# Cross-attention on one core: two maximum runs share a slot of two banks and one reduction

**Trace summary.** The page is one execution under the profiler, slowest core; times in us unless marked ns, Lnnn a source line. Parts: engine busy times, 40 slices in busy tenths (PEclk is TensorE's granted clock), DMA queues, the critical chain, the costliest instruction groups (busy, mean ns, idle before and its releaser), DMA issues. The chain is left out here.

```text
span 2377.8 us, 41667 instructions
## 1 busy us (share of the span) xinstructions
PE 2207.3 (93%) x12994; PEld 1244.6 (52%) x12994; DVE 1748.9 (74%) x3521; ACT 1283.8 (54%) x2343; POOL 424.6 (18%) x406
## 2 busy tenths in 40 slices
PE   6888999999999779999988889999999999689999
PEld 5742333333333368899987733333333332478888
DVE  6787888787887254788887789887888884555444
ACT  4416777676777532323325407776777778333332
POOL 2340000000000012566662230000000000023322
PEclk9978999999999889999998969999999999899999
DMA  5592443434350300112104682344444530200001
GB/s 173 208 223 36 65 61 54 57 56 58 55 72 7 103 24 22 63 36 71 58 1 159 198 172 38 50 64 55 61 55 60 66 49 16 54 27 15 25 14 36
DMA packets 106576, 161.56 MB, mean 68 GB/s; under 512 B 30912, under 2 KB 75568, under 8 KB 105368
## 3 DMA queue, kind: packets, MB, share of 16 engines
q1 hardware_dynamic: 102816, 146.32, 31.6%
q0 software_dynamic: 3584, 13.12, 1.6%
HBM read 112.32 MB, written 46.80 MB: 67 GB/s over the span
## 5 line engine op out<-in xcount | busy, mean ns | idle before, releaser
L809 DVE TENSOR_REDUCE a_part_max<-a_run 128x1 f32<-128x401 f32 (+1 forms) x2048 | 1026.5, 567 | 169.4 <-PE a_run L666 166.7
L783 ACT ACTIVATE a_prob<-a_score 128x512 f32<-128x512 f32 (+1 forms) x1664 | 893.6, 598 | 294.5 <-PE a_score L708 286.2
L666 PE MATMUL a_run<-a_kst,a_qst 96*128 96x401 bf16 (+1 forms) x2048 | 646.8, 351 | 10.4 <-DVE a_att L823 5.0
L708 PE MATMUL a_score<-a_qst,a_kst 98*128 98x512 bf16 (+1 forms) x1664 | 625.1, 385 | 25.5 <-ACT a_prob L783 10.2
L666 PEld LDWEIGHTS a_run<-a_kst,a_qst 96*128 96x128 bf16 x2048 | 198.9, 99 | 519.0 <-DVE a_part_max L809 348.4
L690 PE MATMUL a_o_ps<-a_prob,a_va 128*17 128x512 f32 (+1 forms) x3328 | 444.8, 604 | 5.5 <-ACT a_o_sb L770 4.2
L708 PEld LDWEIGHTS a_score<-a_qst,a_kst 98*128 98x128 bf16 (+1 forms) x1664 | 163.8, 100 | 207.6 <-ACT a_prob L783 70.5
L607 POOL TENSOR_TENSOR a_max_cols<-a_neg_max,a_zero 128x16 bf16<-128x16 f32 x32 | 7.1, 222 | 1155.2 <-DVE a_neg_max L814 1155.2
L1310 ACT ACTIVATE e_hidden<-e_hpre,e_b1c 128x512 f32<-128x512 f32 x64 | 44.0, 719 | 192.3 <-DVE e_hpre L1364 190.1
L1565 DVE TENSOR_TENSOR golden_hidden<-golden_sg,golden_ups 128x512 f32<-128x512 f32 x64 | 43.9, 688 | 127.6 <-PE golden_ups L136 84.1
L690 PEld LDWEIGHTS a_o_ps<-a_prob,a_va 128*17 128x17 f32 (+1 forms) x3328 | 57.5, 95 | 143.3 <-ACT a_prob L783 113.8
(11 more groups left out here) (208 smaller groups left out, 2447.9 us busy)
## 6 DMA issues: line engine op xcount, KB each, us to landing
a_kst<-kparts SPq DMA_DIRECT2D x192, 200.1 KB, 7.8
kparts<-p_parts SPq DMA_DIRECT2D x48, 400.2 KB, 3.7
vals<-p_vst SPq DMA_DIRECT2D x8, 1768.0 KB, 8.9
a_va<-vals SPq DMA_DIRECT2D x32, 442.0 KB, 11.0
cx<-in_ctx POOLq DMA_DIRECT2D x8, 1536.0 KB, 11.1
a_qst<-qparts SPq DMA_DIRECT2D x192, 64.0 KB, 8.1
e_srow<-score_rows SPq DMA_DIRECT2D x8, 1024.0 KB, 7.7
qparts<-p_parts SPq DMA_DIRECT2D x48, 128.0 KB, 2.5
```

Source lines behind the costliest of these rows:

```text
L666: nc.tensor.matmul(run[a][:, 0:kn], qst[r][0:STACK, j, t * P:(t + 1) * P], kst[r][0:STACK, j, k0:k0 + kn], start=True, stop=True).then_inc ...
L708: nc.tensor.matmul(score[(r + n) % NS][0:kn, :], kst[r][:, j, k0:k0 + kn], qst[r][:, j, :], start=True, stop=True).then_inc(s_ready, 1)
L783: nc.scalar.activation(prob[(t % 2 if t < KT - 1 else 2) * G + j][0:kn, :], score[(r + t * G + j) % NS][0:kn, :], ACT.Exp, scale=SCALE).th ...
L809: nc.vector.reduce_max(part_max[r][:, n // NRUN, a:a + 1], run[a][:, 0:RUNS[a][1]], AX_X).then_inc(run_free, 1)
```

**Timings so far.**

| what | before |
|---|---|
| time, median of 3 runs | 2374.68 us (2367.52 to 2384.25) |
| span of the profiled execution | 2377.8 us |
| TensorE matmul busy | 2207.3 us, 93% |
| VectorE busy | 1748.9 us, 74% |
| ScalarE busy | 1283.8 us, 54% |
| mean granted TensorE clock (1.0 is full speed) | 0.950 |
| run reductions (L809) | 2048, 1026.5 us busy, 567 ns each |
| run matmuls (L666) | 2048, 646.8 us busy, 351 ns each |
| score matmuls (L708) | 1664, 625.1 us busy, 385 ns each |
| weighing matmuls (L690) | 3328 records, 444.8 us busy |

**Reference program.**

```python
Q = _split(q @ Wq.T, 16); K = _split(k @ Wq.T, 16); V = _split(v @ Wq.T, 16)
scores = jnp.einsum('bhqd,bhkd->bhqk', Q, K) / jnp.sqrt(d_k)
attn = jax.nn.softmax(scores, axis=-1)      # subtracts the row's maximum, then exp and sum
out = jnp.einsum('bhqk,bhkd->bhqd', attn, V)
x = x + merged_heads(out) @ Wo.T
```

**Modification.** The four stretches of a row are taken two by two. PSUM for runs becomes two slots of two neighbouring banks, instead of four slots of one bank. TensorE issues the two matmuls of a slot behind one wait, with one signal after the second; one VectorE instruction reduces both banks over two axes. The last stretch starts earlier so that all four are 401 keys long, and overlaps the third. A unit has 32 such pairs; LEAD, EARLY and NORM_AT count pairs. The bank that the output is transposed into is the first of slot 1.

```diff
@@ -9,6 +9,7 @@
 ALU = mybir.AluOpType
 ACT = mybir.ActivationFunctionType
 AX_X = mybir.AxisListType.X
+AX_XY = mybir.AxisListType.XY
 
 P = 128
 B, S, D = 4, 512, 256
@@ -42,8 +43,10 @@
 SHIFT = 2
 
 CUT = -(-NKEY // len(KCH))
-RUNS = [(k0, min(CUT, NKEY - k0)) for k0 in range(0, NKEY, CUT)]
-NRUN = len(RUNS)
+RUNS = [min(k0, NKEY - CUT) for k0 in range(0, NKEY, CUT)]
+NRS = 2
+WIDE = 2
+NRUN = len(RUNS) // WIDE
 MAXES = TT * G * NRUN
 SLOTS = KT * G
 RING = 3
@@ -567,9 +570,9 @@
                 rsum = sb(st, n_("rsum"), [P, TT, G])
                 att = [sb(st, n_(f"att{k}"), [P, TT, G, HD]) for k in range(RING)]
                 score = [ps(st, n_(f"score{k}"), [P, BANK]) for k in range(NS)]
-                run = [ps(st, n_(f"run{k}"), [P, BANK]) for k in range(NRUN)]
+                run = [ps(st, n_(f"run{k}"), [P, WIDE, BANK]) for k in range(NRS)]
                 o_ps = ps(st, n_("o_ps"), [P, BANK])
-                turn = run[TURN_RUN][:]
+                turn = run[TURN_RUN][:, 0, :]
                 rowb = [score[k][:].bitcast(BF16) for k in range(NS)]
 
                 ones_set = sem(n_("ones_set"))
@@ -581,11 +584,11 @@
                 o_free, o_turned = sem(n_("o_free")), sem(n_("o_turned"))
                 nstep, att_ready = sem(n_("nstep")), sem(n_("att_ready"))
                 att_out = [sem(n_(f"att_out{k}")) for k in range(RING)]
-                LEAD = 18
-                EARLY = 8
-                NORM_AT = 27
+                LEAD = 10
+                EARLY = 4
+                NORM_AT = 13
                 TURN_AT = 10
-                assert (LEAD + NORM_AT) % NRUN == TURN_RUN and SLOTS % NS == 1
+                assert (LEAD + NORM_AT) % NRS == TURN_RUN and SLOTS % NS == 1
                 LOOPS = (NU - 1) // RING
                 assert LOOPS * RING == NU - 1
 
@@ -662,9 +665,11 @@
 
                             t, j, a = n // (G * NRUN), n // NRUN % G, n % NRUN
                             pe.wait_ge(run_free, v * MAXES + n + 1)
-                            k0, kn = RUNS[a]
-                            nc.tensor.matmul(run[a][:, 0:kn], qst[r][0:STACK, j, t * P:(t + 1) * P],
-                                             kst[r][0:STACK, j, k0:k0 + kn], start=True, stop=True).then_inc(run_ready, 1)
+                            for w in range(WIDE):
+                                k0 = RUNS[a * WIDE + w]
+                                last = nc.tensor.matmul(run[n % NRS][:, w, 0:CUT], qst[r][0:STACK, j, t * P:(t + 1) * P],
+                                                        kst[r][0:STACK, j, k0:k0 + CUT], start=True, stop=True)
+                            last.then_inc(run_ready, 1)
 
                         def turn_max(v, bank):
 
@@ -729,7 +734,7 @@
                                         if done == NORM_AT and behind:
                                             turn_out(u - 1, (u + 1) * MAXES + LEAD + NORM_AT + 1)
                                     if not runs and n == NORM_AT:
-                                        turn_out(u - 1, NU * MAXES + NRUN)
+                                        turn_out(u - 1, NU * MAXES + NRS)
 
                         pe.sem_inc(pv_done, 3)
                         pe.wait_ge(loaded[0], LOADS)
@@ -752,7 +757,7 @@
                         pe.wait_ge(exp_done, NU * SLOTS + NS)
                         weigh(NU - 1, (NU - 1) % RING, KT - 1)
                         pe.wait_ge(att_ready, NU - 1)
-                        turn_out(NU - 1, NU * MAXES + NRUN)
+                        turn_out(NU - 1, NU * MAXES + NRS)
 
                     @block.scalar
                     def _(act):
@@ -806,10 +811,10 @@
                         def maximum(v, r, n):
                             a = n % NRUN
                             dve.wait_ge(run_ready, v * MAXES + n + 1)
-                            nc.vector.reduce_max(part_max[r][:, n // NRUN, a:a + 1], run[a][:, 0:RUNS[a][1]], AX_X
+                            nc.vector.reduce_max(part_max[r][:, n // NRUN, a:a + 1], run[n % NRS][:, :, 0:CUT], AX_XY
                                                  ).then_inc(run_free, 1)
                             if n + 1 == MAXES:
-                                dve.wait_ge(run_free, (v + 1) * MAXES + NRUN)
+                                dve.wait_ge(run_free, (v + 1) * MAXES + NRS)
                                 dve.wait_ge(cols_ready, v + 1)
                                 nc.vector.tensor_reduce(neg_max[:].rearrange("p t j -> p (t j)"), part_max[r][:], AX_X, ALU.max,
                                                         negate=True).then_inc(max_ready, 1)
@@ -824,7 +829,7 @@
                                                     rsum[:].rearrange("p t (j o) -> p t j o", o=1).to_broadcast([P, TT, G, HD]),
                                                     ALU.mult).then_inc(att_ready, 1)
 
-                        dve.sem_inc(run_free, NRUN)
+                        dve.sem_inc(run_free, NRS)
                         for r in range(RING):
                             dve.sem_inc(att_out[r], 16)
                         nc.vector.memset(o_ps[:], 0.0).then_inc(o_free, 1)
```

**Predicted.** The prediction took TensorE to bound attention, now waiting for VectorE to return slots: 2374.7 + 49 (waits) + 10 (transposition) - 4 (openings), about 2430 us. It forecast 2428 us, between 2395 and 2455.

**Outcome.** The kernel now needs 2.4% more time.

The changed kernel takes 2433.34 us (median; 2431.36 to 2434.31), the kernel before, on the same chip, 2376.99 us. The ratio is 1.0235, with a 95% interval of 1.0209 to 1.0262: slower by 56 us. The forecast was 2428 us.

What follows compares the result with a forecast made beforehand.

Steps and rivals of the forecast that it cites:

- The limit is TensorE, so a cheaper reduction pays nothing.: Steady part of attention: TensorE sets the pace and its matmuls stay; VectorE's saving, two reductions in about 1.0 us, only lengthens its idle time.
- The third pair between two weighings waits 0.26 us: Steady part: the slot returns after 1.61 us, TensorE has 1.35 us of work, so it waits 0.26 us every eight slots.
- 6.4 such waits in a unit, 49 us.: Attention: 0.26 us waits, 6.4 in a unit's 51 score slots, over some 29.5 units with runs, cost 49 us.
- The transposition of the output waits for the reduction of the pair before the last one: Output transposition: the needed reduction ends 0.67 us after TensorE arrives; the division's 0.32 us wait goes; net 0.35 us, 10 us.
- The opening of each attention, where VectorE is busy nearly all the time, gives back 4 us.: Opening of each attention: VectorE busy 31.29 of 32 us; 36 pairs, each perhaps 0.05 us shorter, save about 4 us in two layers.
- The sum.: Whole kernel: 2374.7 us before, plus 49 for slot waits, plus 10 at the transposition, minus 4 in the openings, about 2430 us.

**Why the prediction was right, and where it was not.**

The main cause of the 56 us is that TensorE, which sets the pace of attention, now waits for VectorE to return a slot. Two whole slots of two banks give less look-ahead than four banks handed over one by one. With the two slots and the order of the matmuls kept, but each bank reduced and released by itself, the kernel took 2394.1 us instead of 2433.3, and the period of eight score slots fell from 5.90 to 5.64 us, that of the kernel before. That is 39 us; some 20 us above the kernel before stayed.

- **The limit is TensorE, so a cheaper reduction pays nothing.** Right. VectorE's busy time fell by 64 us and the time rose. With the reductions split in two again under one signal, it rose further, to 2449.6 us: VectorE's time counts, but through the slot's return, not through its share of the span.
- **The third pair between two weighings waits 0.26 us: the slot is back after 1.61 us, TensorE's own work is 1.35 us.** Right in mechanism and size: the scores ahead of the pair are through at about 585.53 us and the pair starts at 585.79. Two runs confirm the balance from either side. With each reduction shortened by 0.27 us (it leaves out keys, and nothing else is touched) the kernel took 2381.1 us with no wait in the period. With the pair issued one score later the period fell to 5.73 us, though the time only to 2414.8 us, as two other places got longer.
- **6.4 such waits in a unit, 49 us.** A little too many. Taken from one weighing to the next, a unit has five tiles that carry the whole wait (3.25 us instead of 2.99 in the kernel with banks released singly), 1.3 us. In the sixth, where the maxima are turned, the wait adds less than 0.1 us: 6.20 us stand against 6.12 with banks released singly, where TensorE waits for ScalarE instead. That is 1.4 us in a unit, some 41 us for 29.5 units. The kernel before takes 5.95 us there; the 0.17 us from 5.95 to 6.12, 5 us in all, come with the pairs even without the wait, and the prediction had no term for them.
- **The transposition of the output waits for the reduction of the pair before the last one; net 0.35 us, 10 us in all.** Right, and a little small. The wait is 0.68 us against 0.67 forecast, and the 0.32 us that TensorE waited for the division before is gone. Towards the end of an attention the stretch costs 1.24 us over the tile's 2.65 after the change, and 0.74 over two tiles' 5.64 before: 0.5 us more. In the units of the loop it is 1.18 against 0.74 to 0.85, so that the mean is about 0.4 us, some 12 us in all. Across the runs it follows the reduction: at the end of an attention the tile takes 3.62 us with the short reduction, 3.78 with banks released singly, 3.89 in the changed kernel, 3.95 with two reductions under one signal.
- **The opening of each attention, where VectorE is busy nearly all the time, gives back 4 us.** Wrong. From the first reduction's start to the last one's end, the 64 runs of the first unit took 30.82 us before (147.25 to 178.07) and 32 pairs take 30.93 us after (150.00 to 180.93). The step that failed is that VectorE alone sets that stretch's pace. The granted clock there is 0.50 (1.2 GHz), and the two runs of a pair start 0.31 us apart, against 0.17 in the steady part. So a slot whose reduction ended at 156.75 us is reduced again from 157.70, 0.95 us later, while the other slot's reduction, 0.98 us long, ended at 157.65: VectorE has to wait for the pair.
- **The sum.** 41 + 5 + 12 + 0 is 58 us, as 49 + 10 - 4 was 55: the terms were off in opposite ways, so that the total came this close partly by luck. Four units, in which the program begins a pass of its loop, are longer than the others in both profiles (in the first attention at a mean granted clock of 0.89 to 0.92, against 1.00 in an undisturbed unit; why they are long stays open). They took 175.0 us in the profile after and 173.8 before, so that they do not show the 2 us that each other unit lost; the attentions as a whole show 53.6 us.

The kernel with banks released singly stays 0.85% above the kernel before (2374.6 us in the runs that they share), some 20 us. Its undisturbed units are 0.4 to 0.6 us longer, about 14 us over 30 units: some 0.3 us at the transposition, which still waits 0.58 us for the slot, and 0.17 us where the maxima are turned. The rest was not isolated.

The Trainium skill, "Perfetto Trace Analysis", Optimization Strategy, says that the same gap repeating on the engine that should be saturated can mean that there is too little SBUF or PSUM for the next tile. The trace agrees in the gap, 0.26 us once in each 5.90 us, though the banks are as many as before and only returned two at a time. The same page of the Trainium skill, Optimizing Scalar/DVE Operations, says: "If Scalar/Vector aren't saturated, but are causing bubbles on other engines, breaking up instructions may allow work to be completed sooner." The runs agree where the halves are also released one by one (2394.1 us), and not where they are broken up under one signal (2449.6 us).

**What to carry to other kernels.**

Before two buffers are joined for the sake of one cheaper instruction, compare the time from filling a buffer to its return with the limiting engine's own work until it wants it back, at the tightest place of its order and not on average: here 1.61 us stood against 1.35 us in one place of eight slots, though VectorE was idle for a third of the span. Where an engine off the limit holds the buffers, its latency counts even though its share does not; release the parts singly, or shorten the one hold that is late. A reordering that moves such a wait has to be read over the whole unit, since here it lengthened two other places.

**What the runs showed of the hardware.**

One reduction over two banks takes 0.98 us, and two back to back 1.05 us (the second starts 0.48 us after the first, and takes 0.57): joining two saves only 0.07 us, as the records of two that follow each other overlap by 0.09 us already. In the opening of the first attention, at a granted clock of 0.50, even that was lost. Busy time in six microseconds of it, before and after (the stretch, its length in us, then PE, PEld, DVE, ACT, POOL, granted clock, DMA share, GB/s):

```profile
156.00:162.00 6.00, 6.00 (x14) 1.34 (x13) 6.00 (x13) 0.00 (x0) 3.92 (x1) 0.50 0.58 97
```

```profile
156.00:162.00 6.00, 5.29 (x14) 0.78 (x12) 5.86 (x7) 0.00 (x0) 2.04 (x1) 0.50 0.54 180
```

VectorE has gaps after the change where it had none: a pair came every 0.97 us (30.93 us for 32), while three in a row in the steady part came 0.90 us apart (2.79 us for three of 0.98).
